# New order tables for the five queues of a three-layer attention kernel

## The edit

Every offset of the five tables gets a new value, the tasks that occur once too, and MOVED grows from one entry to about a hundred. No instruction and no wait's meaning is changed; the wait counts follow from the order. The core of the diff:

```diff
 PE_STAGES = {
-    "S": ("half", -5.79), "T": ("half", 0.52), "PV": ("half", 1.52),
-    "max transpose": ("unit", -3.37), "wo": ("unit", 4.13),
+    "S": ("half", -5.95), "T": ("half", 0.21), "PV": ("half", 1.4),
+    "max transpose": ("unit", -3.48), "wo": ("unit", 3.94),
...
 DVE_STAGES = {
-    "maximum": ("half", -5.47), "turn": ("unit", 2.77), "reciprocal": ("unit", 2.86), "scale": ("unit", 2.87),
-    "turn back": ("unit", 2.96), "residual": ("unit", 4.42), "statistics": ("unit", 4.43), "aggregate": ("unit", 4.78),
+    "maximum": ("half", -4.75), "turn": ("unit", 3.39), "reciprocal": ("unit", 3.57), "scale": ("unit", 3.77),
+    "turn back": ("unit", 4.19), "residual": ("unit", 5.21), "statistics": ("unit", 5.58), "aggregate": ("unit", 5.87),
...
-    "K rest": ("group", -16.96), "Q full": ("group", -13.25), "Q rest": ("group", -13.03),
-    "F sum": ("group", -16.45), "F statistics": ("group", -16.37), "F normalize": ("group", -15.44)}
+    "K rest": ("group", -15.6), "Q full": ("group", -11.85), "Q rest": ("group", -11.48),
+    "F sum": ("group", -15.59), "F statistics": ("group", -15.48), "F normalize": ("group", -14.53)}
 POOL_STAGES = {
-    "max parts": ("unit", -5.25), "deviation": ("group", 9.81), "gain": ("group", 11.56), "offset": ("group", 13.47),
-    "K part 2": ("group", -15.69), "Q rest": ("group", -13.51), "Q part 2": ("group", -12.3),
-    "F deviation": ("group", -17.82), "F gain": ("group", -17.07), "F offset": ("group", -13.09)}
+    "max parts": ("unit", -3.99), "deviation": ("group", 11.26), "gain": ("group", 14.12), "offset": ("group", 15.27),
+    "K part 2": ("group", -13.97), "Q rest": ("group", -10.79), "Q part 2": ("group", -9.58),
+    "F deviation": ("group", -15.42), "F gain": ("group", -14.57), "F offset": ("group", -7.42)}
 SP_STAGES = {
-    "max stack": ("unit", -3.89), "store": ("group", 17.35), "K mask": ("group", -17.51), "Q fixed": ("group", -12.99),
+    "max stack": ("unit", -6.08), "store": ("group", 53.65), "K mask": ("group", -14.12), "Q fixed": ("group", -19.32),
...
 ONCE = {
-    "POOL": {"blank 0": -33.39, "ones 0": -31.48, "exponent": -30.08, "blank 1": -22.3, "ones 1": -5.25, "blank 2": 0.06, "ones 2": 1.32,
-             "zeros 0": -25.37, "zeros 1": -5.84, "zeros 2": 0.39, "offsets": 11.9, "stack ones 1": -23.6, "stack ones 2": -8.52,
+    "POOL": {"blank 0": -163.32, "ones 0": -62.98, "exponent": -12.85, "blank 1": -93.19, "ones 1": -25.54, "blank 2": -48.78, "ones 2": -5,
+             "zeros 0": -20.69, "zeros 1": -113.42, "zeros 2": -86.52, "offsets": 12.56, "stack ones 1": -175.11, "stack ones 2": -45.98,
...
-MOVED = {("DVE", "Q full", 0): -16}
+MOVED = {
+    ("PE", "A", 3): 9.11, ("PE", "K", 9): 55.15, ("PE", "PV", 0): 0.68, ("PE", "PV", 1): 1.17, ("PE", "PV", 2): 2.47, ("PE", "PV", 95): 95.78,
+    ("PE", "Q", 1): -7.56, ("PE", "S", 92): 86.48, ("PE", "S", 93): 87.33, ("PE", "S", 94): 87.91, ("PE", "S", 95): 89.92, ("PE", "T", 0): -0.51,
...
```

More of the change, by code:

```diff
@@ L48 @@
 PE_STAGES = {
-    "S": ("half", -5.79), "T": ("half", 0.52), "PV": ("half", 1.52),
-    "max transpose": ("unit", -3.37), "wo": ("unit", 4.13),
-    "K": ("group", -17.16), "A": ("group", -15.15), "X": ("group", -14.13), "Q": ("group", -13.68), "V": ("group", -12.2),
-    "FX": ("group", -19.53), "H0": ("group", -18.85), "H1": ("group", -18.35), "H2": ("group", -18.34), "H3": ("group", -18.29),
-    "F2a": ("group", -17.08), "F2b": ("group", -16.57)}
+    "S": ("half", -5.95), "T": ("half", 0.21), "PV": ("half", 1.4),
@@ L54 @@
+    "max transpose": ("unit", -3.48), "wo": ("unit", 3.94),
+    "K": ("group", -17.09), "A": ("group", -16.89), "X": ("group", -14.49), "Q": ("group", -13.27), "V": ("group", -12.23),
+    "FX": ("group", -19.2), "H0": ("group", -18.44), "H1": ("group", -18.57), "H2": ("group", -18.36), "H3": ("group", -18.09),
+    "F2a": ("group", -17.07), "F2b": ("group", -16.8)}
 ACT_STAGES = {
-    "exp": ("half", 0.59), "max rows": ("unit", -2.91),
[3 rows of a table removed]
+    "exp": ("half", 0.25), "max rows": ("unit", -3.37),
[3 rows of a table added]
@@ L59 @@
 DVE_STAGES = {
-    "maximum": ("half", -5.47), "turn": ("unit", 2.77), "reciprocal": ("unit", 2.86), "scale": ("unit", 2.87),
-    "turn back": ("unit", 2.96), "residual": ("unit", 4.42), "statistics": ("unit", 4.43), "aggregate": ("unit", 4.78),
-    "normalize": ("group", 12.35),
-    "K rest": ("group", -16.96), "Q full": ("group", -13.25), "Q rest": ("group", -13.03),
-    "F sum": ("group", -16.45), "F statistics": ("group", -16.37), "F normalize": ("group", -15.44)}
+    "maximum": ("half", -4.75), "turn": ("unit", 3.39), "reciprocal": ("unit", 3.57), "scale": ("unit", 3.77),
@@ L65 @@
+    "turn back": ("unit", 4.19), "residual": ("unit", 5.21), "statistics": ("unit", 5.58), "aggregate": ("unit", 5.87),
+    "normalize": ("group", 13.08),
+    "K rest": ("group", -15.6), "Q full": ("group", -11.85), "Q rest": ("group", -11.48),
+    "F sum": ("group", -15.59), "F statistics": ("group", -15.48), "F normalize": ("group", -14.53)}
 POOL_STAGES = {
-    "max parts": ("unit", -5.25), "deviation": ("group", 9.81), "gain": ("group", 11.56), "offset": ("group", 13.47),
-    "K part 2": ("group", -15.69), "Q rest": ("group", -13.51), "Q part 2": ("group", -12.3),
@@ L75 @@
-ONCE = {
-    "DVE": {"identity": -26.58, "query mask 0": -29.32, "query mask 1": -11.74, "query mask 2": -11.15, "query mask 3": 4.27,
-            "key mask": 6.28, "bias row 0": -3.7, "bias row 1": 4.24, "bias row 2": 4.14},
-    "POOL": {"blank 0": -33.39, "ones 0": -31.48, "exponent": -30.08, "blank 1": -22.3, "ones 1": -5.25, "blank 2": 0.06, "ones 2": 1.32,
-             "zeros 0": -25.37, "zeros 1": -5.84, "zeros 2": 0.39, "offsets": 11.9, "stack ones 1": -23.6, "stack ones 2": -8.52,
[L80 to L84, removed]
@@ L86 @@
-MOVED = {("DVE", "Q full", 0): -16}
+    "max stack": ("unit", -6.08), "store": ("group", 53.65), "K mask": ("group", -14.12), "Q fixed": ("group", -19.32),
[4 rows of a table added]
+ONCE = {
+    "DVE": {"identity": -52.36, "query mask 0": -64.88, "query mask 1": -40.39, "query mask 2": -19.57, "query mask 3": -11.26,
+            "key mask": 6.75, "bias row 0": -1.51, "bias row 1": 5.01, "bias row 2": 7.58},
+    "POOL": {"blank 0": -163.32, "ones 0": -62.98, "exponent": -12.85, "blank 1": -93.19, "ones 1": -25.54, "blank 2": -48.78, "ones 2": -5,
+             "zeros 0": -20.69, "zeros 1": -113.42, "zeros 2": -86.52, "offsets": 12.56, "stack ones 1": -175.11, "stack ones 2": -45.98,
+             "residual rows 0": 0.99, "residual rows 1": 11.99, "residual rows 2": 17.91, "residual rows 3": 18.42},
+    "PE": {"bias row 0": -2.91, "bias row 1": 3.36, "bias row 2": 6.54},
+    "SP": {"mask 1": -68.8, "rest of x": -25.22, "mask 2": -63.24, "mask 3": -30.09, "rows": -10.11, "residual 0": -6.59, "residual 1": 4.13,
+           "residual 2": 8.21, "residual 3": 7.8, "keys": -1.74, "weights": -3.53, "context 0": 4.36, "context 1": 14.15,
+           "context 2": 14.7, "context 3": 4.6}}
@@ new lines @@
+MOVED = {
[3 rows of a table added]
+    ("PE", "V", 6): 35.62, ("PE", "max transpose", 2): 0.5, ("PE", "max transpose", 46): 89.9, ("PE", "max transpose", 47): 91.6,
+    ("PE", "wo", 5): 14.16, ("PE", "wo", 43): 92.11, ("PE", "wo", 44): 93.44, ("PE", "wo", 45): 94.58, ("ACT", "K part 1", 8): 48.99,
+    ("ACT", "K part 1", 11): 74, ("ACT", "Q part 0", 2): 3.44, ("ACT", "Q part 1", 0): -12.75, ("ACT", "Q part 1", 8): 55.13,
+    ("ACT", "V", 1): -2.83, ("ACT", "X", 10): 65.26, ("ACT", "max rows", 46): 89.99, ("ACT", "max rows", 47): 92, ("DVE", "K rest", 10): 64.07,
+    ("DVE", "aggregate", 44): 95.36, ("DVE", "aggregate", 45): 96.44, ("DVE", "aggregate", 46): 99.38, ("DVE", "maximum", 92): 87.4,
+    ("DVE", "maximum", 93): 88.05, ("DVE", "maximum", 94): 88.79, ("DVE", "maximum", 95): 89.86, ("DVE", "normalize", 9): 85.23,
+    ("DVE", "normalize", 10): 94.03, ("DVE", "reciprocal", 45): 93.06, ("DVE", "residual", 43): 90.5, ("DVE", "residual", 46): 97.97,
+    ("DVE", "statistics", 1): 7.4, ("DVE", "statistics", 2): 9.24, ("DVE", "statistics", 4): 13.34, ("DVE", "statistics", 43): 91.66,
+    ("DVE", "statistics", 46): 99.18, ("DVE", "turn", 0): 2.85, ("DVE", "turn", 5): 13.55, ("DVE", "turn", 43): 89.11, ("DVE", "turn", 44): 90.81,
+    ("DVE", "turn", 45): 92.42, ("DVE", "turn back", 5): 14.56, ("DVE", "turn back", 45): 93.93, ("DVE", "turn back", 47): 97.95,
+    ("POOL", "F gain", 9): 62.37, ("POOL", "Q part 2", 1): -2.3, ("POOL", "Q part 2", 6): 39.28, ("POOL", "Q part 2", 11): 77.71,
+    ("POOL", "Q rest", 3): 12.16, ("POOL", "gain", 2): 30.42, ("POOL", "max parts", 1): -2.32, ("POOL", "offset", 3): 39.6,
[13 rows of a table added]
+    ("SP", "max stack", 4): 2.73, ("SP", "max stack", 5): 4.32}
```

## What the kernel has to compute

```python
def _mha(q_in, kv_in, mask, wq, bq, wk, bk, wv, bv, wo, bo):
    q, k, v = (_linear(q_in, wq, bq), _linear(kv_in, wk, bk), _linear(kv_in, wv, bv))   # split in 16 heads
    scores = jnp.where(mask == 0, -1e9, jnp.einsum('bhqd,bhkd->bhqk', q, k) / jnp.sqrt(8))
    out = jnp.einsum('bhqk,bhkd->bhqd', jax.nn.softmax(scores, axis=-1), v)
    return _linear(out, wo, bo)                                                       # heads merged
# layer 0
x = _layernorm(tgt + _mha(tgt, tgt, tgt_mask, ...), ln1_g, ln1_b)
# layer 1
x = _layernorm(x + _mha(x, enc_output, src_mask, ...), ln2_g, ln2_b)
x = _layernorm(x + _linear(relu(_linear(x, ffn_w1, ffn_b1)), ffn_w2, ffn_b2), ln3_g, ln3_b)
# layer 2
x = _layernorm(x + _mha(x, enc_output, no mask, ...), ln_gamma, ln_beta)
```

## Where the time went without the edit

| what | value |
|---|---|
| median of 3 runs | 342.25 us (340.59 to 345.8) |
| the profiled execution | 341.21 us, its span 339.4 us |
| busy: PE, DVE, ACT, POOL | 271.6, 259.5, 162.9, 156.9 us |
| chain that ended last | PE 47%, DVE 35%, issue 10%, ACT 4% |
| PE busy, 70 to 150 us | 76.4 of 80 us |
| DVE busy, 300 to 320 us | 19.46 of 20 us |
| POOL waiting for the feed-forward's statistics (fmv) | 38.3 us in 4 waits, longest 9.6 |
| SyncE's queue waiting for turned maxima (mt) | 85.5 us |
| granted TensorE clock, mean | 0.944 of full speed |

### Profiler output for the unedited kernel

How to read it: one execution, slowest core, us unless ns; L and a number is a source line. 1 busy time by engine, 2 the same in 40 slices (tenths; PEclk the granted TensorE clock), 3 DMA queues, 4 the chain that set the end, 5 groups by cost and what they waited for, 6 DMA issues and landing times.

```text
span 339.4 us, 9534 instructions
## 1 busy us (share of the span) xinstructions
PE 271.6 (80%) x3718; PEld 158.9 (47%) x3718; DVE 259.5 (76%) x580; ACT 162.9 (48%) x237; POOL 156.9 (46%) x309
## 2 busy tenths in 40 slices
PE   2727797889999999988889789888968979676780
PEld 0403244345455445555556554655745555544450
DVE  4426447978778879899985885877598586999965
ACT  1403144344455446574665456355546635554560
POOL 9418265264536236454371545257165334725341
PEclk9958789999999999997999899979999995999997
DMA  7499656013433043232420231122023012310111
GB/s 225 132 249 273 125 154 212 21 52 94 121 97 91 19 116 82 58 97 60 115 76 15 71 96 37 46 68 77 17 80 104 19 51 66 88 53 5 36 35 31
DMA packets 32516, 29.40 MB, mean 87 GB/s; under 512 B 5528, under 2 KB 31320, under 8 KB 32216
## 3 DMA queue, kind: packets, MB, share of 16 engines
q1 hardware_dynamic: 32184, 28.46, 30.8%
q10 hardware_dynamic: 288, 0.33, 0.4%
HBM read 8.20 MB, written 1.05 MB: 27 GB/s over the span
## 4 chain that ended last, share of the span: by engine, by line
PE 47%; DVE 35%; issue 10%; ACT 4%; POOL 1%; DMA 1%; SPq 0%; POOLq 0%; DVEq 0%; ACTq 0%
DVE negm L624 14%; PE ps L427 8%; PE ps L389 6%; PE ps L488 5%; PE ps L512 4%; PE ps L410 4%; DVE norm L597 4%; PE ps L385 4%; PE ps L406 4%; PE ps L482 4%; DVE turned L628 3%; DVE onorm L635 3%; PE ps L507 3%; PE ps L453 2%; DVE onT L643 2%
## 5 line engine op out<-in xcount | busy, mean ns | idle before, releaser
L528 ACT ACTIVATE probs<-ps 128x1024 f32<-128x1024 f32 x96 | 98.1, 1021 | 85.5 <-PE ps L410 85.5
L624 DVE TENSOR_REDUCE negm<-ps 128x8 f32<-128x1024 f32 x96 | 116.0, 1208 | 14.6 <-PE ps L389 13.1
L427 PE MATMUL ps<-probs,vst 128*32 128x128 f32 x1536 | 63.4, 284 | 0.0
L389 PE MATMUL ps<-kst,qst 64*128 64x128 bf16 x768 | 39.7, 225 | 13.0 <-DVE negm L624 12.9
L756 POOL CAST nparts<-negm 128x16 bf16<-128x16 f32 x48 | 10.6, 221 | 75.2 <-DVE negm L624 75.2
L427 PEld LDWEIGHTS ps<-probs,vst 128*32 128x32 f32 x1536 | 36.9, 111 | 10.6 <-issue 0.8
L389 PEld LDWEIGHTS ps<-kst,qst 64*128 64x128 bf16 x768 | 22.7, 97 | 40.4 <-issue 23.5
L410 PE MATMUL ps<-qst,kst 64*128 64x128 bf16 x768 | 38.9, 222 | 1.8 <-ACT probs L528 1.3
L410 PEld LDWEIGHTS ps<-qst,kst 64*128 64x128 bf16 x768 | 23.9, 96 | 25.2 <-issue 21.4
L385 PE MATMUL ps<-mqk,identb 128*128 128x512 bf16 x64 | 20.7, 406 | 15.1 <-issue 8.3
L628 DVE STREAM_TRANSPOSE turned<-ps 128x256 f32<-128x256 f32 x48 | 21.4, 445 | 10.5 <-PE ps L427 9.8
(11 more groups left out here) (80 smaller groups left out, 442.6 us busy)
## 6 DMA issues: line engine op xcount, KB each, us to landing
kst<-partK SPq DMA_DIRECT2D x72, 128.0 KB
qst<-partQ SPq DMA_DIRECT2D x72, 128.0 KB
norm<-in_mask_qk SPq DMA_DIRECT2D x4, 256.0 KB, 5.3
res<-in_x_tok SPq DMA_DIRECT2D x4, 256.0 KB, 4.0
w<-in_weights SPq DMA_DIRECT2D x1, 1024.0 KB, 10.0
ct<-in_ctx_t SPq DMA_DIRECT2D x4, 256.0 KB, 3.9
hid<-in_mask_k SPq DMA_DIRECT2D x1, 1024.0 KB, 5.5
out<-fin SPq DMA_DIRECT2D x4, 256.0 KB, 2.4
```

Source lines behind the costliest of these rows:

```text
L389: last = mm(ps[:, BK_S + a, i * S:(i + 1) * S], q[64 * a:64 * a + 64, 4 * h + i, tok], k[64 * a:64 * a + 64, 4 * h + i, tok], start=not ma ...
L427: last = mm(ps[32 * c:32 * c + 32, BK_PV + u % 2, h * S:(h + 1) * S], vst[g % STACKS][:, 2 * b + h, 128 * odd + 32 * c:128 * odd + 32 * c ...
L528: nc.scalar.activation(probs[:, n % PROBS, :, :, :].rearrange("p a i q -> p (a i q)"), ps[:, BK_T:BK_T + 2, :].rearrange("p a e -> p (a e) ...
L624: v.tensor_reduce(negm[:, u % MAXIMA, :, 4 * h:4 * h + 4], ps[:, BK_S:BK_S + 2, :].rearrange("p a (i k) -> p a i k", i=4), AX.X, ALU.max, ...
```

## Measured

Run time went down by 4.1%.

The new kernel takes 328.67 us in the median of four runs (326.53 to 329.65); beside it the kernel before took 343.38. The ratio is 0.959, with a 95% interval of 0.950 to 0.968. The profiled execution took 328.83 us, its span is 327.0. Ratios here are taken over the fast executions alone, those within 1.5% of the fastest of their kernel, so they are not exactly the quotients of the medians, which are over all.

What follows compares the result with a forecast made beforehand. All change was taken as waiting: TensorE bound 70 to 150 us, the group's chain with in-order queues 190 to 300. Sum: 342.25 + 1 - 2 - 1 - 4.5 - 1, about 335; predicted 335.5 us, range 327 to 343.

Steps and rivals of the forecast that it cites:

- The late fills cost 1 us of the start: Start: ten fills ahead of K's first third part and later Q stacks put first scores at 25 to 26 us: +1.
- The prediction's way to the other side: Late fills and strict SyncE order push first scores to 29 us, middle gives nothing: 347 us; slower by over 2% 0.11.
- Query mask 3 leaves the chain: -2 us: Start: mask work on the chain at 55.55 us, 1.27 us and a reduction, moves into early idle time: -2.
- T 0 ahead of S 6: -1 us: Start: T 0 goes ahead of S 6, so the exponentials start sooner: -1.
- From 70 to 150 us nothing is to be had, since TensorE is over 94% busy: Middle, 70 to 150 us: TensorE is over 94% busy, so no gain was expected.
- The feed-forward part gives 4.5 us, since GpSimd no longer stands at F deviation: 190 to 300 us: F deviation moves later, other tasks behind their producers; a quarter of 18.3 us idle, -4 or -5.
- Tail: -1 us: Tail: T and PV of the last units go ahead of wo: -1.

## Looking back

### Why the prediction was right, and where its sum was wrong

**The main cause.** The gain is in the main waiting at the heads of in-order queues, taken away by positions on different engines that fit one another. The stretches between VectorE's maxima, one per half of a batch element, show it best where TensorE had its full clock in both kernels. Between maxima 8 and 16, just behind the start, the new lists take 23.4 us and the old ones 29.3. Of this, 2.1 us is TensorE work that the new lists do elsewhere (295 matmuls there, where there were 321). In the first third of layer 1 (maxima 32 to 40) the same work takes 20.1 instead of 21.3 us. Over all of layer 1 it is 66.3 instead of 70.9 us, and 66.1 when the new lists are used only behind the start, which by itself brought the kernel to 334.88 us, 2.0% below the one before. The tail from maximum 80 on takes 53.8 instead of 56.3.

That positions must match is shown by two runs, and by the series told below. VectorE's four new positions of layer 1 (statistics, aggregate, K rest, Q full) in the old kernel made it 1.7% slower, though VectorE was busy there for 59.3 us where it had been for 61.4; maxima 32 to 40 took 22.8 us. The new kernel with just these four put back lost 1.6 to 2.5 points of its 4.1% (the smaller figure against a variant that differs only in one fill at the start), and took 21.3 us there.

**"Faster, about 335.5 us, range 327 to 343."** It came to 328.67 us, in the range but near its low end, a gain of 4.3% by the medians where 2% was forecast. (The terms of the prediction add up to 334.75.) Direction and kind of cause were right. That the total lies in the range owes something to luck, since terms that were too good and too bad offset each other. In us: the start +1 forecast and +4.3 measured; the stretch right behind it (to maximum 8) nothing and -4.2; maxima 8 to 16 -3 and -5.9; layer 0 from there on nothing and -0.8; layer 1 nothing and -4.7; the feed-forward part -4.5 and +1.4; the tail -1 and -2.4.

A part of the 14.7 us is clock. All four executions of the new kernel had a mean granted clock of 0.949 to 0.953. The 68 executions of the kernel before that ran beside the experiments had 0.918 to 0.959, and 14 of them had 0.949 to 0.954, with a median of 339.8 us (339.0 to 342.2). Against these the new kernel is 3.3% faster.

**"The late fills cost 1 us of the start."** Mis-sized: the first maximum came at 29.6 us instead of 25.3, 4.3 us later. The price of the fills (about 15 us) and their order were read rightly (but five of them are long fills of K and Q stacks, not four), the third part of K at 16.58 us too. Too short was the way through SyncE's queue: it issues K's six stacks from 17.5 us and Q's six up to 25.2 us, where 22 us was forecast and the old list had issued eleven of the twelve by 17.6 us. SyncE's wait at "Q fixed 0" (until 16.56 us) is not what alone holds it: with that fill made GpSimd's first task the first maximum still came at 29.4 us. That the fills as a whole hold it was not tested by moving them all. The prediction's way to the other side had the first scores at 29 us, which is where they came (29.04 us on the chain); that the kernel would then take 347 us did not follow.

**"Query mask 3 leaves the chain: -2 us."** Right. With that work alone moved into the early idle time (and the loads of masks 2 and 3 ahead of it) the kernel took 338.7 us beside 341.4, 0.8% less, and maxima 9 and 10 came 1.9 us closer to each other.

**"T 0 ahead of S 6: -1 us"** was far too little for what the new start does behind the first scores. Maxima 8 to 16 are 5.9 us shorter, of which the mask is 1.6. The rest was not divided further; the waits that remain in front of maximum 10 when only the masks are moved are two, of 1.24 and 0.66 us, for bias rows. Between maxima 0 and 8 the profiled new kernel gained 4.2 us more (18.6 instead of 22.8). The order alone did not bring this: with the same start lists and TensorE's clock at 0.63 instead of 1.00 from 20 to 48 us, two other kernels took 22.6 us there.

**"From 70 to 150 us nothing is to be had, since TensorE is over 94% busy."** Wrong, if not by much: maxima 16 to 40, which before ran from 77.5 to 146.2 us, take 66.9 instead of 68.8 us. The larger miss is that the sum has no term from 150 to 190 us, where TensorE was busy for 34.7 of 40 us. Layer 1 ran from 125.0 to 195.9 us, and of its 4.7 us only 1.1 came before 146 us; 1.4 came from maximum 40 to 48 and 2.2 from 48 to 56. A high busy share also hid what was to be had: in the first third of layer 1 TensorE and VectorE were each busy for 19.3 of 21.3 us, and order alone made it 20.1. Of the 1.4 us from maximum 40 to 48, some 0.5 may be clock: old lists at a clock of 0.92 took 20.5 us and at 1.00 20.0, new ones at 1.00 19.1.

**"The feed-forward part gives 4.5 us, since GpSimd no longer stands at F deviation."** The size is wrong, and the reason given is not what the runs show. Maxima 56 to 80 take 88.6 us where they took 87.2. But TensorE's clock was 0.89 there, and 0.97 before. Where kernels with old and with new lists had the same clock in this part, the new ones were shorter: at 0.94 the old lists took 88.8 and 88.9 us and the new ones 86.3, at 0.97 the old ones 87.2 and the new ones (with VectorE's four tasks put back) 85.2. The same new lists took 86.3, 87.2 and 88.6 us at 0.94, 0.91 and 0.89. So order is worth some 2 to 2.5 us here (an estimate from these figures), about half of the forecast, and in the new kernel the lower clock took it back. GpSimd's waiting for the feed-forward's statistics (it makes the 1/deviation of that normalization from them) fell from 38.3 to 7.8 us, but no run shows that this brings anything: a kernel with the old lists but matched positions around "K rest" and "Q full" left those 38.3 us as they were and took 85.8 us all the same (clock 0.96). Which of the new positions does it stays open. The wait in the new kernel over its whole span (us in total, times, longest):

```profile
POOL vareps L802 <- DVE fmv L710: 7.8, 4, 2.6
```

**"Tail: -1 us."** It gave 2.4 us, at a clock of 0.91 beside 0.92 before. From maximum 88 to the end three kernels with the new lists there took 33.8 to 33.9 us, and the one before 35.4. This was not taken apart further.

**How the positions hang together in layer 1.** VectorE's statistics and aggregate moved alone cost 1.4%: the 1/deviation on GpSimd came later, and normalize waited for it eight times, 3.2 us, instead of once, 0.7 us. With "Q full" put behind the aggregate (it still waited six times, 2.4 us), and with "K rest" behind a maximum, the kernel was 1.7% slower: ScalarE, whose old list has "K part 1" early, stood up to 3.3 us for K rest with an exponential behind it. With "K part 1", "K part 2", "Q", "Q part 0" and "Q rest" moved to fit, it was 0.5% faster than before, and with "Q part 1" and its followers 1.2%. Layer 1 then takes 69.1 us, which is 1.9 of the 4.7 us that the new lists save there. From maximum 32 to 40, at full clock in all, the steps read 21.3, 22.1, 22.8, 20.9 and 20.1 us, and 20.1 is the new kernel's figure: VectorE's four positions with these nine on the other four engines bring the whole gain of that stretch. The 2.8 us that are missing lie behind it, where the clock was lower than in the new kernel (0.84 against 1.00 from maximum 40 to 48); how much of them is clock and how much other positions is open. In the new kernel the same stretch of ScalarE runs without such a wait:

```profile
138.00 0.62 ACT L584 ACTIVATE partK<-restK 128x512 bf16<-128x512 f32 x1
138.69 1.02 ACT L557 ACTIVATE probs<-ps 128x1024 f32<-128x1024 f32 x1
```

**What stays open.** The new start with the old lists behind it gave no gain in the median (341.21 beside 341.68 us), though it led by 1.8 us at maximum 24; one of its ten executions took 333.0 us. In its trace the lead is lost between maxima 44 and 45 and between 56 and 57, where TensorE did the same matmuls as before at a clock of 0.72 instead of 0.90 and of 0.61 instead of 1.00. The gains of start and rest do not add up in the medians (0.5 and 6.8 us, against 14.7 together). The clock explains these differences in part; whether one order of tasks keeps it high more often than another, and by what, no run here isolates.

### What to carry to other kernels

When engines run fixed lists, a task moved on one engine must be moved with the tasks that wait for it on the others: look for the head of each queue that waits with the critical operation right behind it, and move that head. Judge a stage by the distance between the same events of successive iterations, not by an engine's busy share, and compare two kernels only where the granted clock is the same, or say what it was. Price no idle time of an engine (here 38 us of GpSimd's) before it is seen on the path of those events, and see that the sum has a term for every stretch. At the start, add up the fills ahead of the first needed task, and follow what the DMA queue then holds back.

### What the hardware showed that was not expected

**TensorE's clock differs between runs of nearly the same lists.** From 20 to 48 us the profiled new kernel had full clock (1.00 of 2.4 GHz); the one that differs by one early fill had 0.63 there, a mean of stretches at 1.2 and at 2.4 GHz, and so did the new start with the old rest. TensorE had done nearly the same before: from 13 to 20 us, at full clock in both, it was busy for 3.78 us in the new kernel and for 3.54 us in the latter, whose clock then fell to 0.72 from 20 to 23 us and 0.50 from 23 to 35. The first maximum came at 29.6 and 29.4 us, maximum 8 at 48.2 and 51.9: 3.7 us, over 1% of the kernel, go with the clock. It differs between executions of one kernel too: over the 68 of the kernel before, the mean clock ran from 0.918 to 0.959. The 20 at 0.930 or below took 343.7 us in the median and the 25 at 0.945 or above 339.8. The Trainium skill, page "TensorE: Matmul & The Clock Gate", section "What's actually happening", says that the number of matmuls at the low clock varies between runs of one kernel; these executions agree in kind. So a single profile does not tell what the new start is worth.

**VectorE is slower beside GpSimd, by operation.** The same conversion of a query mask (128x512, int32 to bf16) in the new kernel, first while GpSimd fills, then while it does not:

```profile
6.27 2.19 DVE L747 TENSOR_SCALAR mqk<-norm 128x512 bf16<-128x512 int32 x1 [3.29 <-DMA norm<-in_mask_qk]
8.50 0.69 DVE L749 TENSOR_REDUCE anyf<-mqk 128x4 f32<-128x512 bf16 x1
...
19.25 0.42 DVE L747 TENSOR_SCALAR mqk<-norm 128x512 bf16<-128x512 int32 x1
19.70 0.69 DVE L749 TENSOR_REDUCE anyf<-mqk 128x4 f32<-128x512 bf16 x1
```

The conversion takes 2.19 or 0.42 us, the reduction 0.69 both times. The slow conversion ends at 8.46 us, 0.28 us after the end of the fill that GpSimd had begun at 6.16 us. The Trainium skill, page "SBUF — State Buffer", section "Who interferes with whom", says that a tensor_scalar can take the port pair which VectorE shares with GpSimd and then one of the two waits for the other's whole instruction, while a tensor_reduce never contends; the trace agrees in both. Thus work moved into idle time beside the fills can take five times its plain length; the chain at the start went through GpSimd's fills, so it cost nothing here. (The two conversions between these took 1.13 and 1.52 us, and also end about 0.3 us after a fill.)
